# Graph attention in finer degree classes: sorting by degree in steps of two, and passes that gather 8, 6, 8 and 6 columns

**Profiler page.** The page is one execution under the profiler, slowest core; times in us unless marked ns, Lnnn a source line. Parts: engine busy times, 40 slices in busy tenths (PEclk is TensorE's granted clock), DMA queues, the critical chain, the costliest instruction groups (busy, mean ns, idle before and its releaser), DMA issues.

```text
span 3270.0 us, 54621 instructions
## 1 busy us (share of the span) xinstructions
PE 2594.4 (79%) x10885; PEld 2038.2 (62%) x10886; DVE 2551.0 (78%) x6101; ACT 1211.2 (37%) x2811; POOL 2240.1 (69%) x2181
## 2 busy tenths in 40 slices
PE   7476788888887788878778778787887877878698
PEld 4243666666666666666666666666666665666587
DVE  6888788888888888888878888888888888885221
ACT  2124344443343343343334334334333333434322
POOL 6373677777777777777777777777777777772122
PEclk9788899999989988888999899899889999989899
DMA  4376777777778777777777777777777777765462
GB/s 137 69 272 232 240 243 232 237 235 253 220 221 250 233 228 235 239 226 231 225 228 229 230 233 224 236 238 222 229 236 223 234 244 218 229 204 145 131 166 60
DMA packets 409787, 704.63 MB, mean 215 GB/s; under 512 B 117910, under 2 KB 266514, under 8 KB 409626
## 3 DMA queue, kind: packets, MB, share of 16 engines
q0 software_dynamic: 170752, 464.76, 47.6%
q1 hardware_dynamic: 210538, 212.50, 20.5%
q10 hardware_dynamic: 28464, 27.03, 2.7%
HBM read 683.67 MB, written 75.09 MB: 232 GB/s over the span
## 4 chain that ended last, share of the span: by engine, by line
issue 31%; POOL 29%; DVE 14%; DMA 11%; PE 9%; DVEq 4%; POOLq 1%; SPq 1%; ACT 0%; ACTq 0%
POOL kv L409 24%; DMA kv<-kv_table,idx 7%; PE ps_h L1058 2%; PE ps_y L1067 2%; POOL out L418 2%; DVEq L1623 2%; POOL routed_rows L414 2%; DMA routed_rows<-xrow,rowi 2%; POOL rows L409 2%; DVE prod L1584 1%; PE ps_out L959 1%; DVE wv L1609 1%; PE ps_hid L952 1%; DVEq L1693 1%; DMA out<-ryst,rtok 1%
## 5 line engine op out<-in xcount | busy, mean ns | idle before, releaser
L409 POOL DMA_INDIRECT kv<-kv_table,idx x1760 | 1767.7, 1004 | 537.7 <-issue 516.6
L916 PE MATMUL ps_sum<-wv,ident 128*128 128x264 f32 x3536 | 960.8, 431 | 381.9 <-DVE wv L1609 381.8
L916 PEld LDWEIGHTS ps_sum<-wv,ident 128*128 128x128 f32 x3536 | 738.5, 214 | 583.9 <-DVE wv L1609 443.9
L1584 DVE TENSOR_TENSOR prod<-kv,q_ps 128x2048 f32<-128x2048 f32 x220 | 502.4, 2284 | 285.8 <-DMA kv<-kv_table,idx 271.7
L1609 DVE TENSOR_TENSOR wv<-kv,soft_ps 128x1056 f32<-128x1056 f32 x442 | 550.3, 1245 | 1.5 <-PEq L1018 1.5
L1588 DVE TENSOR_REDUCE ex<-prod 128x64 f32<-128x2048 f32 x220 | 501.9, 2281 | 14.9 <-DVE rmine L1725 13.0
L959 PE MATMUL ps_out<-rw,rhid 128*128 128x256 f32 x1904 | 512.7, 429 | 0.0
L959 PEld LDWEIGHTS ps_out<-rw,rhid 128*128 128x128 f32 x1904 | 401.7, 216 | 109.7 <-issue 46.4
L952 PE MATMUL ps_hid<-rxst,rw 128*128 128x256 f32 x1888 | 426.9, 379 | 0.0
L952 PEld LDWEIGHTS ps_hid<-rxst,rw 128*128 128x128 f32 x1888 | 354.1, 190 | 45.7
L1131 ACT COPY m_tab<-nmax 128x8 f32 x220 | 43.8, 199 | 658.9 <-DVE corr L1603 657.5
(11 more groups left out here) (375 smaller groups left out, 3287.6 us busy)
## 6 DMA issues: line engine op xcount, KB each, us to landing
rw<-L_ffn_W SPq DMA_DIRECT2D x120, 1024.0 KB
qst<-sorted_rows SPq DMA_DIRECT2D x222, 128.0 KB
kv<-kv_table,idx POOLq DMA_INDIRECT x1760
w_all<-L_ffn_W ACTq DMA_DIRECT2D x16, 1024.0 KB, 8.2
fx<-sorted_rows SPq DMA_DIRECT2D x60, 256.0 KB, 3.0
rxs<-routed_rows SPq DMA_DIRECT2D x60, 256.0 KB, 4.1
kv_table<-kvst SPq DMA_DIRECT2D x50, 256.0 KB
stg<-x SPq DMA_DIRECT2D x50, 128.0 KB
```

The lines of the kernel that those rows point to most:

```text
L409: pool.indirect_dma_start(out=dst_ap, out_offset=None, in_=table, in_offset=bass.IndirectOffsetOnAxis(ap=idx_ap, axis=0), bounds_check=bou ...
L916: ins = mm(ps_sum[k % 2][:, 0:SW], ident[:, :], wv[:, s * SW:(s + 1) * SW], start=(s == 0), stop=(s == SLOTS - 1))
L1584: return tt(prod[:, :].rearrange("p (s f) -> p s f", s=SLOTS), kv[k][:, :, 0:D], bcast(q, [P, SLOTS, D]), ALU.mult)
```

**Timings so far.**

- time, median of 3 runs: 3282.02 us (3282.0 to 3284.18)
- profiled execution, its own time: 3271.74 us
- span of the profiled execution: 3270.0 us
- mean granted TensorE clock: 0.909
- busy: PE / DVE / ACT / POOL: 79% / 78% / 37% / 69%
- column gathers (POOL `kv<-kv_table,idx`): 1760, busy 1767.7 us
- idle of POOL before these gathers: 537.7 us, of it "issue" 516.6 us
- first and last column gather start: 311.9 and 2951.8 us
- DMA: 704.63 MB, mean 215 GB/s

**Computes.**

```python
xn = _layernorm(x, axis=-1)
# inside the graph layer, h = xn
k, q, v = ...            # projections, (n, 8 heads, 32); k and v also through rel_att, rel_msg
score = jnp.einsum('ehd,ehd->eh', q[dst], k[src]) * rel_pri / sqrt_dk
m = jax.ops.segment_max(score, dst, num_segments=n)
ex = jnp.exp(score - m[dst])
z = jax.ops.segment_sum(ex, dst, num_segments=n)
attn = ex / z[dst]
agg = jax.ops.segment_sum(v[src] * attn[:, :, None], dst, num_segments=n)
...
x = x + gnn + mix        # then a top-2 of 8 experts FFN on _layernorm(x)
x = x + ffn(_layernorm(x))
```

**Modification.** Nodes are sorted by `ceil(degree / 2)` in place of `ceil(degree / 8)`: 33 classes (`KINDS`) in place of 9, so the rank arithmetic works on 1,650 columns in place of 450. A tile needs a height in units of two columns; the chip splits it into groups of 8 columns (4 units) and groups of 6 (3 units), exchanges three eights for four sixes in some tiles, by how far one kind has run ahead of the other, and lists them as two streams. Slots 0 and 2 of a pass take from the stream of eights, slots 1 and 3 from that of sixes. So a pass gathers, multiplies, reduces and sums 28 columns in place of 32; the turn of the expert FFN in each pass is as before. The rank matmuls use four banks of PSUM that alias those of the projection (`ps_rank`), and TensorE waits for `place_ready` before it goes on projecting. The prologue's schedule arithmetic is longer.

```diff
-PASSES = -(-RT * GROUPS // UNROLL)
+PASSES = 118
+WIDTH = (8, 6, 8, 6)
+STEP = 2
+SPOTS = FAST // STEP
...
-KINDS = GROUPS + 1
+KINDS = SPOTS + 1
 RANKED = KINDS * NT
 RING = 26
 WIN = 3 * D
 META = WIN + FAST
-ROW = META + 3
+ROW = META + 6
...
-                sp.dma_start(idx[k][:, :].bitcast(F32),
-                             sqd[bass.ds(place // GROUPS * P, P), bass.ds(place % GROUPS * SLOTS + WIN, SLOTS)])\
+                place = sp.value_load(sched[0:1, bass.ds(entry, 1)], min_val=0, max_val=NT * SPOTS - 1)
+                sp.dma_start(idx[k][:, 0:WIDTH[k]].bitcast(F32),
+                             sqd[bass.ds(place // SPOTS * P, P), bass.ds(place % SPOTS * STEP + WIN, WIDTH[k])])\
...
-                    for s in range(SLOTS):
+                    for s in range(WIDTH[k]):
                         gather(pool, kv[k][:, s, 0:2 * D], kvd, idx[k][:, s:s + 1], last_node, gathered[k])
...
-            mm(ps_small[:, 0:RANKED], below[:, :], kind[:, 0:RANKED], start=True, stop=True).then_inc(S["kind_ps"], 1)
+            def per_kind(m):
+                for c in range(0, RANKED + NT, 512):
+                    w = min(512, RANKED + NT - c)
+                    ins = mm(ps_rank[:, c // 512, 0:w], m, kind[:, c:c + w], start=True, stop=True)
+                ins.then_inc(S["kind_ps"], 1)
+
+            per_kind(ones[:, :])
             pe.wait_ge(S["kind_used"], 1)
-            mm(ps_small[:, 0:RANKED + NT], ones[:, :], kind[:, :], start=True, stop=True).then_inc(S["kind_ps"], 1)
+            per_kind(below_less[:, :])
+            pe.wait_ge(S["place_ready"], 1)
...
-            def add_slots(k, slots):
-                for s in slots:
-                    ins = mm(ps_sum[k % 2][:, 0:SW], ident[:, :], wv[:, s * SW:(s + 1) * SW], start=(s == 0), stop=(s == SLOTS - 1))
+            def add_half(k, part):
+                half = WIDTH[k] // 2
+                for s in range(half):
+                    o = (part * SLOTS // 2 + s) * SW
+                    ins = mm(ps_sum[k % 2][:, 0:SW], ident[:, :], wv[:, o:o + SW], start=(part == 0 and s == 0),
+                             stop=(part == 1 and s == half - 1))
                 return ins
...
-            link(ts(ngr_i[:, 0, :], deg_n[:, :], float(SLOTS - 1), None, ALU.add))
-            link(ts(ngr_i[:, 1, :], ngr_i[:, 0, :], 3, None, ALU.logical_shift_right))
+            link(ts(ngr_i[:, 0, :], deg_n[:, :], float(STEP - 1), None, ALU.add))
+            link(ts(ngr_i[:, 1, :], ngr_i[:, 0, :], 1, None, ALU.logical_shift_right))
             link(v.tensor_copy(ngr[:, :], ngr_i[:, 1, :]))
-            link(ts(ngr[:, :], ngr[:, :], 1.0, float(GROUPS), ALU.max, ALU.min))
+            link(ts(ngr[:, :], ngr[:, :], 1.0, float(SPOTS), ALU.max, ALU.min))
             link(ts(end_f[:, :], node_f[:, :], float(N) - 0.5, float(KINDS), ALU.is_gt, ALU.mult))
             link(tt(ngr[:, :], ngr[:, :], end_f[:, :], ALU.max))
-            for j in range(KINDS):
-                ts(kind[:, j * NT:(j + 1) * NT], ngr[:, :], float(j + 1), None, ALU.is_equal)
+            tt(kind[:, 0:RANKED].rearrange("p (j t) -> p j t", j=KINDS), bcast(ngr[:, :].unsqueeze(1), [P, KINDS, NT]),
+               bcast(col_f[:, 1:KINDS + 1].unsqueeze(2), [P, KINDS, NT]), ALU.is_equal)
             ts(kind[:, RANKED:], deg_n[:, :], float(FAST) + 0.5, None, ALU.is_gt).then_inc(S["kind_ready"], 1)
 
+            kind_rows = ps_rank[:, :, :].rearrange("p c f -> p (c f)")
             dve.wait_ge(S["kind_ps"], 1)
-            v.tensor_copy(rank[:, :], ps_small[:, 0:RANKED]).then_inc(S["kind_used"], 1)
+            link(red(some_over[:, :], kind_rows[:, RANKED:RANKED + NT], X, ALU.add))
+            link(v.tensor_tensor_scan(incl[:, :], bcast(ones[:, 0:1], [P, RANKED]), kind_rows[:, 0:RANKED], 0.0, ALU.mult, ALU.add))
+            dve.sem_inc(S["kind_used"], 1)
+
+            at_kind = incl[:, 0:(SPOTS - 1) * NT].rearrange("p (j t) -> p j t", t=NT)[:, :, NT - 1]
+            link(ts(last_f[:, :], slot_f[:, 0:NT], float(P), float(P - 1), ALU.mult, ALU.add))
+            link(ts(last_f[:, :], last_f[:, :], float(N - 1), None, ALU.min))
+            over_kind = before[:, 0:NT * (SPOTS - 1)].rearrange("p (t j) -> p t j", t=NT)
+            link(tt(over_kind, bcast(last_f[:, :].unsqueeze(2), [P, NT, SPOTS - 1]),
+                    bcast(at_kind.unsqueeze(1), [P, NT, SPOTS - 1]), ALU.is_ge))
+            link(red(height[:, :], over_kind, X, ALU.add))
+
             dve.wait_ge(S["kind_ps"], 2)
-            link(v.tensor_copy(counts_t[:, :], ps_small[:, 0:RANKED + NT]))
-            link(v.tensor_tensor_scan(incl[:, :], junk[:, 0:RANKED], counts_t[:, 0:RANKED], 0.0, ALU.mult, ALU.add))
-            link(tt(before[:, :], incl[:, :], counts_t[:, 0:RANKED], ALU.subtract))
-            link(tt(before[:, :], before[:, :], rank[:, :], ALU.add))
+            link(tt(before[:, :], kind_rows[:, 0:RANKED], incl[:, :], ALU.add))
             link(tt(before[:, :], before[:, :], kind[:, 0:RANKED], ALU.mult))
             link(red(place_f[:, :], before[:, :].rearrange("p (j t) -> p t j", j=KINDS), X, ALU.add))
             v.tensor_copy(place_i[:, 0:NT], place_f[:, :]).then_inc(S["place_ready"], 1)
...
+            eights, sixes = wide[:, 0, :], wide[:, 1, :]
+            link(ts(height[:, :], height[:, :], 1.0, 3.0, ALU.add, ALU.max))
+            link(stt(height[:, :], height[:, :], 5.0, height[:, :], ALU.is_equal, ALU.add))
+            link(ts(height_i[:, 0, :], height[:, :], 3.0, None, ALU.mult))
+            link(ts(height_i[:, 1, :], height_i[:, 0, :], 2, None, ALU.logical_shift_right))
+            link(v.tensor_copy(sixes, height_i[:, 1, :]))
+            link(ts(sixes, sixes, -4.0, None, ALU.mult))
+            link(stt(sixes, height[:, :], 3.0, sixes, ALU.mult, ALU.add))
+            link(stt(eights, sixes, -3.0, height[:, :], ALU.mult, ALU.add))
+            link(ts(eights, eights, 0.25, None, ALU.mult))
+            lag, room, goal, swaps = (back_n[:, j, :] for j in range(4))
+            link(tt(lag, eights, sixes, ALU.subtract))
+            link(v.tensor_tensor_scan(goal, ones[:, 0:NT], lag, 0.0, ALU.mult, ALU.add))
+            link(ts(goal, goal, 0.0, None, ALU.max))
+            link(ts(back_i[:, 0, :], goal, 37.0, 111.0, ALU.mult, ALU.add))
+            link(ts(back_i[:, 1, :], back_i[:, 0, :], 8, None, ALU.logical_shift_right))
+            link(v.tensor_copy(lag, back_i[:, 1, :]))
+            link(v.tensor_tensor_scan(goal, ones[:, 0:NT], lag, 0.0, ALU.mult, ALU.max))
+            link(ts(room, eights, 2.5, None, ALU.is_ge))
+            link(stt(room, eights, 5.5, room, ALU.is_ge, ALU.add))
+            link(v.tensor_tensor_scan(lag, room, goal, 0.0, ALU.add, ALU.min))
+            link(v.tensor_copy(swaps[:, 0:1], lag[:, 0:1]))
+            link(tt(swaps[:, 1:NT], lag[:, 1:NT], lag[:, 0:NT - 1], ALU.subtract))
+            link(stt(eights, swaps, -3.0, eights, ALU.mult, ALU.add))
+            link(stt(sixes, swaps, 4.0, sixes, ALU.mult, ALU.add))
+            for n in range(2):
+                link(v.tensor_tensor_scan(ends[:, n, :], ones[:, 0:NT], wide[:, n, :], 0.0, ALU.mult, ALU.add))
+            link(ts(gend[:, :], ends[:, 0, :], 2.0, -1.0, ALU.mult, ALU.add))
+            link(stt(gend[:, :], ends[:, 1, :], 2.0, gend[:, :], ALU.mult, ALU.max))
+
+            odd, unit, first_at, even = (turn_of[:, n:n + 1] for n in range(4))
+            link(ts(half_i[:, :], fpos_i[:, :], 1, None, ALU.logical_shift_right))
+            link(v.tensor_copy(fpos[:, :], half_i[:, :]))
+            link(v.tensor_copy(odd, fpos_i[:, 0:1]))
+            link(stt(odd, fpos[:, 0:1], -2.0, odd, ALU.mult, ALU.add))
+            link(ts(fpos[:, :], fpos[:, :], -1.0, None, ALU.add))
+            link(ts(unit, odd, -1.0, 4.0, ALU.mult, ALU.add))
+            link(ts(even, odd, -3.0, 3.0, ALU.mult, ALU.add))
+            link(tt(first_at, even, sixes[:, 0:1], ALU.mult))
+            for n, both_of in ((0, ends), (1, wide)):
+                link(tt(mine_n[:, n, :], both_of[:, 1, :], both_of[:, 0, :], ALU.subtract))
+                link(stt(mine_n[:, n, :], mine_n[:, n, :], odd, both_of[:, 0, :], ALU.mult, ALU.add))
+            link(tt(mine_n[:, 2, 0:RT], sixes[:, 1:RT + 1], sixes[:, 0:RT], ALU.subtract))
+            link(ts(mine_n[:, 2, 0:RT], mine_n[:, 2, 0:RT], even, None, ALU.mult))
             for c in range(SCHED // P):
-                link(ts(junk[:, 0:RT], gend[:, 0:RT], fpos[:, c:c + 1], 0.0, ALU.is_le, ALU.add,
+                link(ts(junk[:, 0:RT], mine_n[:, 0, 0:RT], fpos[:, c:c + 1], 0.0, ALU.is_le, ALU.add,
                         accum_out=sch_f[:, c, 0:1]))
-                link(stt(junk[:, 0:RT], gend[:, 0:RT], fpos[:, c:c + 1], grow[:, 0:RT], ALU.is_le, ALU.mult,
-                         accum_out=sch_f[:, c, 1:2]))
-                link(tt(sch_f[:, c, 2:3], fpos[:, c:c + 1], sch_f[:, c, 1:2], ALU.subtract))
-            link(ts(sch_f[:, :, 2], sch_f[:, :, 2], float(GROUPS - 1), 0.0, ALU.min, ALU.max))
```

(99 more changed lines are left out.)

1 line of the change is left out of this document (removed).

**Outcome.** New time over old: 0.9848, so faster.

The changed kernel took 3232.82 us (median of 4 runs, 3223.31 to 3239.97) against 3282.01 us: ratio 0.9848, 95% interval 0.9827 to 0.987, so 1.5% faster, 49 us. The forecast was 3158.

What follows compares the result with a forecast made beforehand. The prediction took GpSimd to set the loop's pace: 3282 - 150 (loop) + 25 (prologue) + 5 (waits) = 3162 us, moved to 3158 by a turn that may fall away; range 3115 to 3215.

Steps and rivals of the forecast that it cites:

- Number of passes: In the loop: about 1608 columns against 1760, at 28 a pass 57.4 passes, 58 with whole ones.
- Prologue: Ahead of the loop: ranks over 1,650 columns, some forty more small operations and TensorE unable to project cost 25 us.
- Behind the loop: After the loop: nothing changes, give or take one turn.
- a turn that might fall away: Behind the loop: one turn fewer moves the likeliest time from 3162 to 3158 us.
- Duration of a pass: In the loop: four gathers fewer at 1.30 us take 5.2 us from GpSimd's 48.29 us pass, leaving about 43.1.
- new waits: In the loop: 5 us allowed for waits as the slack of VectorE and TensorE shrinks.
- the 9 us of the early passes: In the loop: early passes a little shorter, as before, raise the saving from about 141 to 150 us.
- A price that bore on the slack alone: In the loop: TensorE sheds 4 x 0.43 us of work a pass, less than GpSimd does.
- The rival named in the forecast: In the loop: TensorE, chained with VectorE, holds a pass at 48 us, total 3451 us; slower given chance 0.04.

**Why the prediction was right in direction and wrong in size.**

The kernel became 49 us faster (3282.01 to 3232.82 us), where 124 us had been forecast (3158, range 3115 to 3215).

A pass of the loop handles four groups of gathered columns, slots 0 to 3. GpSimd issues the gathers and, once the first expert rows are ready, two scatter-adds a pass that add such rows to the output. "Early" passes are those ahead of the first scatter-adds, "later" ones those behind it.

- **Number of passes: right.** About 1608 columns, at 28 a pass 58 passes in place of 55, was the forecast; the trace has 1624 gathers, exactly 58 x 28.
- **Prologue: nearly right.** 25 us were estimated for ranking over 1,650 columns and the longer schedule; the first gather started 22.6 us later.
- **Behind the loop: nearly right.** The stretch behind the last gather is 317.8 us, before 318.2. The few us for a turn that might fall away didn't come: the rows of 63 turns are loaded for 60, three more for three more passes.
- **Duration of a pass: the step that failed.** The forecast subtracted four gathers at 1.30 us from the 48.3 us of a pass, took the 43.1 that were left as the new pass, expected early passes to stay a little shorter than that (9 us in all) and allowed 5 us in all for new waits. GpSimd's own work is indeed 43.1 us. But a later pass took 44.12 us, about 1.0 above it: 45 us over 44 passes. An early one took 43.97, 10 us above it over 11 passes, where the early ones had been 2.8 us shorter than the later ones in the kernel before; GpSimd's own work in an early pass, without the two scatter-adds, is some 39.3 us (43.1 less 2 x 1.92), so something else held these passes at 44. The term for new waits, 5 us, thus came to some 55, and the 9 us of the early passes didn't come. The first pass (57.7 us) and the one in which the scatter-adds begin (49.5) lie another 21 us above the 43.1 (11 above the 48.3 in the kernel before), and the last, counted only to its last gather, gives 6 back. The loop took about 2571 us and not 2500.
- **A price that bore on the slack alone was misread.** TensorE was to shed 4 x 0.43 us a pass. A column takes two matmuls (3536 for 1760 columns, busy 960.8 us in all), so four columns are 8 of them, some 2.2 us; its busy time in the loop went from 38.7 to 36.5 us a pass.

**Main cause of the measured gain.** The loop went from 55 passes of 48.0 us on average to 58 of 44.3, 71 us less, because GpSimd issues four gathers fewer in a pass; the prologue took 23 us of that back.

**Main cause of what was missing.** With 32 gathers, GpSimd's 48.3 us covered a chain of dependencies that runs beside it; with 28 its work is shorter than the chain. The largest link that a run removed with every byte and operation kept was a 3 KB load of slot 3's indices, which SyncE issued behind its wait for VectorE's choice of the expert and behind the 1 MB of that expert's first weights (and 256 KB of rows). Putting it ahead of both took the changed kernel from 3232.82 to 3188.36 us and its later passes from 44.12 to 43.48; the same edit in the kernel before gave nothing (3285.75 against 3285.11 us). The link is seen in the changed kernel's timelines. SyncE's queue first (start us, us):

```profile
1552.86 0.37 SPq L542 DMA_DIRECT2D rw<-L_ffn_W  x1
1554.35 0.34 SPq L502 DMA_DIRECT2D idx<-sorted_rows  x1
```

Then ScalarE, and TensorE behind it:

```profile
1562.79 0.27 ACT L1168 ACTIVATE soft_ps<-idx,small 128x6 f32<-128x6 int32 x1 [3.56 <-DMA idx<-sorted_rows]
1562.99 0.55 ACT L1236 ACTIVATE x<-ps_turn,shift,frs 128x256 f32<-128x256 f32 x1
```

```profile
1563.60 0.44 PE L990 MATMUL ps_turn<-ident,x 128*128 128x128 f32 x2 [3.33 <-ACT x L1236]
...
1564.59 5.41 PE L983 MATMUL ps_out<-rw,rhid 128*128 128x256 f32 x16
```

ScalarE could use the indices 8.4 us after their issue (1554.35 to 1562.79), and had waited 3.56 us for them. ScalarE's next operations stand behind the mask that it makes of them, so it can make neither the mask nor the normalised rows `x` until then, and TensorE stands idle for 3.33 us; then come the 16 matmuls of the second expert layer, whose rows VectorE has to weigh before GpSimd may add them. They took 5.41 us here. With the indices first, in the pass below, TensorE did not wait and they took 3.72:

```profile
1545.31 0.38 PE L991 MATMUL ps_turn<-ident,x 128*128 128x128 f32 x2
...
1546.25 3.72 PE L984 MATMUL ps_out<-rw,rhid 128*128 128x256 f32 x16
```

In these pairs TensorE's granted clock was 0.50 from 1566 to 1568 us in the changed kernel, the lower of its two levels (1.2 and 2.4 GHz), after it had been idle for 3.33 us up to 1563.60, and 1.00 from 1546.2 to 1550 us with the indices first (the last three numbers of a row: clock, DMA share, GB/s):

```profile
1566.00:1568.00 2.00, 2.00 (x6) 1.58 (x5) 2.00 (x2) 0.00 (x0) 1.42 (x2) 0.50 0.80 238
```

```profile
1546.20:1550.00 3.80, 3.80 (x20) 3.34 (x19) 3.35 (x5) 0.00 (x0) 2.90 (x3) 1.00 0.78 221
```

Over the later stage (970 to 2800 us) TensorE was idle 3.1 us on average ahead of these 16 matmuls in the changed kernel, and they took 5.2 us on average, over 5 us in 24 of the 32 passes that have all 16 in one row of the timeline; with the indices first 1.0 us, 3.9 us and 4 of 37. So the late indices cost the chain twice: the wait, and slower matmuls behind it.

Both obstacles ahead of the load went in that run, SyncE's wait and the weights. Another run tells them apart. With only a quarter of the experts' weights loaded, the wait for the choice of the expert stayed (318.0 us in 43 passes, 320.1 in 42 of the changed kernel) and the indices were still issued 1.5 us behind the weights; yet in all 43 passes of the later stage ScalarE used them 4.8 to 4.9 us after their issue, without waiting, where the changed kernel's needed 6.05 to 9.30. So it was the megabyte, and not the wait for VectorE alone, that made them late. One such pass, SyncE's queue and ScalarE:

```profile
1499.92 0.37 SPq L543 DMA_DIRECT2D rw<-L_ffn_W  x1
1501.41 0.35 SPq L502 DMA_DIRECT2D idx<-sorted_rows  x1
```

```profile
1506.22 0.25 ACT L1170 ACTIVATE soft_ps<-idx,small 128x6 f32<-128x6 int32 x1
```

That TensorE is in this chain is also shown by leaving out a quarter of the expert layers' matmuls, which brought 31 us although it was busy only 82% of the loop. The Trainium skill, in "DMA: Bandwidth & Descriptors", section "Queues, rings and completion order", says that SP owns one row of rings over the 16 engines and that on each engine descriptors are consumed in ring order. The 6.05 to 9.30 us of a 3 KB load behind 1 MB agree.

**What remains.** With a quarter of the weights the later passes came down to GpSimd's 43.13 us, the early ones to 41.18 and the kernel to 3140.68 us, somewhat below the forecast: its arithmetic would have held had the weights' traffic cost nothing. The gathers of slot 0 then landed sooner, 2.7 us from the last one's end to VectorE's products; the changed kernel had 6.15, the kernel before 4.8. This run lightened SyncE's queue and the DMA engines together, so it doesn't divide the 48 us between it and the kernel with the indices first. Shortening the way from gathers to row numbers on VectorE, on top of the indices first, brought the early passes from 43.71 to 42.57 us but nothing in total (3189.45 us), so my first theory, a circle through VectorE and GpSimd as the main cause, fell. Of the 75 us that were missing, putting the indices first explains 44. How the other 30 or so, and the 48 us down to the kernel with a quarter of the weights, are made up stays open.

The rival named in the forecast, TensorE holding a pass at 48 us, did not come about (44.1), though it pointed at the right neighbour: TensorE chained with the others.

**What to carry to other kernels.**

When the engine that sets the pace is cut by 5 us of 48, ask for the next constraint before taking the full cut: here it stood about 1 us above the pace that the cut promised, and stages in which the old pace-setter had less work hinted at it already (early passes took 45.6 us where GpSimd's work, without the two scatter-adds of 1.62 us and 0.30 us of issue each, was some 44.4). Look down each DMA queue for a small load that an engine waits for behind a large one: a wait that costs nothing while something slower covers it becomes the limit once that is faster. Before moving a load, read in the timeline which wait really holds it: issuing the first weights ahead of two later waits put them only 0.66 us ahead of the routed rows and changed nothing (3232.04 us), as the wait for VectorE's choice of the expert still stood in front.

**What the runs showed of the hardware.**

A load of 3 KB issued 1.5 us behind 1 MB on the same queue could be used only 6.05 to 9.30 us after its issue, 7.9 on average, as ScalarE waited for it in every pass of the later stage. Issued behind 256 KB in place of 1 MB, it was there within 4.9 us. The profile gives no landing time for the 3 KB loads themselves; the 4 KB loads of indices for which it gives one landed within 3.8 us, in the changed kernel as in the one before.

With the weights cut to a quarter the mean DMA share in the later stage fell only from 0.82 to 0.74, but the lag of slot 0's gathers fell from 6.15 to 2.7 us. The mean hides the stretch that counts: from 1555 to 1564.5 us, while the first weights load and slot 0's gathers land, the changed kernel's share is 0.95; in a like stretch with a quarter of them, 1544.6 to 1554.1 us, it is 0.87. That suggests that the weights delay the gathers where the DMA engines are nearly full; no run separates this from other causes.

The 16 matmuls of one group took 3.72 us at a granted clock of 1.00, and up to 6.73 us behind an idle stretch of TensorE in the changed kernel.
